# Stacking the split parts of K and Q on every sixth partition instead of on 16 neighbouring ones

### What does this kernel compute?

```python
def attn(inputs):                      # inputs = layernorm(x)
    q = einsum('bsd,hde->bhse', inputs, W_q) + b_q
    k = einsum('bsd,hde->bhse', inputs, W_k) + b_k
    v = einsum('bsd,hde->bhse', inputs, W_v) + b_v
    scores = einsum('bhse,bhte->bhst', q, k) / sqrt(16)
    scores = where(causal, scores, -inf)
    wv = einsum('bhst,bhte->bshe', softmax(scores), v)
    return wv @ W_o.T + b_o

def ffn(x):                            # w = int weights / 127
    return (silu(x @ wg.T) * (x @ wu.T)) @ wd.T

x = x + layernorm(attn(layernorm(x)))
x = x + layernorm(ffn(layernorm(x)))
```

### What does the change do?

Block r of a stack goes to partitions r, r + 6, r + 12, ... r + 90 instead of 16r to 16r + 15. K and Q are permuted alike, so each product of the contraction is still formed. Bytes, number of copies, their sources, their order and every wait stay the same, and so do the matmuls.

```diff
@@ stack_rows
             stack, parts = ((k_stack, part_k), (q_stack, part_q))[side]
             no = kq_no(X, m) * 2 + side + 1
             engine.wait_ge(*((p0_done, no), (p1_done, no), (p2_done[X], m * 2 + side + 1))[part])
-            engine.dma_start(stack[r * HD:(r + 1) * HD, X, m * MH:(m + 1) * MH, :], parts[:, X, m, part, :])\
+            engine.dma_start(stack[r:TERM_ROWS:len(Q_TERMS), X, m * MH:(m + 1) * MH, :], parts[:, X, m, part, :])\
                   .then_inc(stacked[STACKER.get((X, m, side, r), "sync")][X][m], 16)
```

### What does the profiler show before the change?

One profiled execution on the slowest core, in us unless ns is written; L12 is line 12 of the kernel. 1 busy time (PEld: TensorE's weight loads), 2 busy tenths in 40 slices (PEclk: granted clock), 3 DMA queues, 4 the chain that ended last, 5 costly groups with the idle time before them and its releaser, 6 DMA issues.

```text
span 141.1 us, 3232 instructions; the slowest of 8 cores (134.7 to 141.1 us)
## 1 busy us (share of the span) xinstructions
PE 116.2 (82%) x1030; PEld 78.1 (55%) x1030; DVE 91.2 (65%) x272; ACT 83.6 (59%) x171; POOL 60.3 (43%) x156
## 2 busy tenths in 40 slices
PE   3966992009998999998999999999999699899930
PEld 1334971006674676635555545546577379799920
DVE  1858731009178959889669987966005639989963
ACT  3053879000557537746999999979786542556230
POOL 8400774402287933742605025027017805492180
PEclk9999999555699999999999999999999999999998
DMA  3989899999024874996810000000000000000013
GB/s 100 207 214 201 152 119 130 115 129 100 18 68 85 145 120 98 148 248 178 228 48 6 1 0 6 1 5 1 1 7 0 0 5 2 0 5 0 0 37 111
DMA packets 12682, 10.71 MB, mean 76 GB/s; under 512 B 1885, under 2 KB 12602, under 8 KB 12666
## 3 DMA queue, kind: packets, MB, share of 16 engines
q1 hardware_dynamic: 12538, 10.25, 39.6%
q0 software_dynamic: 128, 0.26, 1.6%
HBM read 5.12 MB, written 0.52 MB: 40 GB/s over the span
## 4 chain that ended last, share of the span: by engine, by line
PE 36%; DVE 10%; ACT 7%; issue 5%; POOL 4%; DMA 2%; POOLq 0%; SPq 0%; DVEq 0%; ACTq 0%
PE psum L1189 8%; PE psum L1300 7%; PE psum L1279 6%; ACT probs L1066 6%; PE psum L1259 5%; DVE junk L901 2%; PE psum L1178 2%; PE psum L1326 2%; DMA q_stack<-max_t 2%; POOL rstd L738 2%; DVE stats L835 2%; ACT probs_b L1066 1%; DVE prod L967 1%; DVE half_tanh L961 1%; DVE attn L849 1%
## 5 line engine op out<-in xcount | busy, mean ns | idle before, releaser
L901 DVE CUSTOM_DVE_ANT_0 junk<-psum,mask 128x256 bf16<-128x256 f32 (+1 forms) x64 | 49.2, 817 | 20.2 <-PE psum L1259 19.4
L1066 ACT ACTIVATE probs<-psum 128x512 f32<-128x512 f32 x64 | 34.8, 631 | 5.3 <-PE psum L1279 4.6
L1259 PE MATMUL psum<-k_stack,q_stack 96*128 96x512 bf16 (+1 forms) x96 | 25.1, 361 | 9.3 <-DMA k_stack<-part_k 8.4
L1279 PE MATMUL psum<-q_stack,k_stack 99*128 99x256 bf16 (+3 forms) x192 | 23.3, 247 | 1.2 <-DMA q_stack<-max_t 0.6
L1279 PEld LDWEIGHTS psum<-q_stack,k_stack 99*128 99x128 bf16 x192 | 15.0, 97 | 10.9 <-DVE row_max L901 2.0
L1300 PE MATMUL psum<-probs,v_all 128*32 128x256 f32 (+2 forms) x320 | 16.9, 340 | 0.0
L738 POOL TENSOR_TENSOR rstd<-var_eps,neg_half 128x1 f32<-128x1 f32 (+1 forms) x16 | 9.7, 606 | 16.5 <-DVE neg_mean L845 13.0
L1259 PEld LDWEIGHTS psum<-k_stack,q_stack 96*128 96x128 bf16 x96 | 7.6, 100 | 16.2 <-issue 9.5
L797 POOL TENSOR_SCALAR_AFFINE_SELECT probs<-probs 128x256 f32<-128x256 f32 x24 | 9.2, 416 | 14.3 <-ACT probs L1066 14.3
L781 POOL CAST max_part<-row_max 128x4 bf16<-128x4 f32 (+2 forms) x14 | 2.6, 189 | 27.4 <-DVE row_max L901 27.3
L1300 PEld LDWEIGHTS psum<-probs,v_all 128*32 128x32 f32 x320 | 9.0, 109 | 6.0 <-issue 2.0
(11 more groups left out here) (136 smaller groups left out, 223.9 us busy)
## 6 DMA issues: line engine op xcount, KB each, us to landing
k_stack<-part_k SPq DMA_DIRECT2D x24, 128.0 KB, 4.4
q_stack<-part_q SPq DMA_DIRECT2D x20, 64.0 KB, 4.0
x_in<-in_x_keys SPq DMA_DIRECT2D x4, 256.0 KB, 5.4
w_int<-in_wg SPq DMA_DIRECT2D x4, 192.0 KB, 3.2
w_int<-in_wu SPq DMA_DIRECT2D x4, 192.0 KB, 2.9
w_int<-in_wd SPq DMA_DIRECT2D x6, 128.0 KB, 2.7
x<-in_x_own SPq DMA_DIRECT2D x1, 512.0 KB, 12.3
out<-attn SPq DMA_DIRECT2D x4, 128.0 KB, 1.8
```

Source lines behind the costliest of these rows:

```text
L901: nc.vector.tensor_tensor_reduce(out=junk[:, at % 2, 0:n], in0=scores, in1=mask[:, S - n:], scale=1.0, scalar=MASKED, op0=ALU.add, op1=ALU ...
L1066: nc.scalar.activation(prob_unit(X, g, q, hh)[:, 0:columns(X, q)], banks("st", *a)[0][:, 0:columns(X, q)], ACT.Exp, scale=HD ** -0.5)\
L1259: ins = nc.tensor.matmul(bank[half][:, 0:width], q_stack[0:TERM_ROWS, X, h, t * P:(t + 1) * P], k_stack[0:TERM_ROWS, half, h, 0:width], st ...
L1279: ins = nc.tensor.matmul(to[:, at:at + n], k_stack[0:SCORE_ROWS, j // KT, g * GROUP + h, (j % KT) * P:(j % KT + 1) * P], q_stack[0:SCORE_R ...
```

### How long did it take before?

| what | before |
|---|---|
| measured time, median of 3 runs | 144.71 us (144.7 to 144.89) |
| span of the profiled execution, slowest core (6) | 141.1 us |
| spans of the 8 cores | 134.7 to 141.1 us |
| TensorE matmul busy | 116.2 us (82%) |
| VectorE busy | 91.2 us (65%) |
| ScalarE busy | 83.6 us (59%) |
| GpSimd busy | 60.3 us (43%) |
| queue q1 (SyncE's copies), share of 16 DMA engines | 39.6% |

### Faster or slower?

The kernel now needs 3.6% less time.

The kernel takes 138.82 us (138.3 to 139.44) against 144.71 us (144.69 to 145.01): 5.9 us less. The ratio is 0.9638 with a 95% interval of 0.9559 to 0.9718, so it is faster. In some executions the four cores of one die run longer at a lower clock, and ratios here leave these out, so they are not exactly the quotient of the medians.

What follows compares the result with a forecast made beforehand. The prediction took the stacking copies before the first scores, slowed by writes to 16 neighbouring partitions, as the bound. Slowest core's end near 135.4 us plus 3.6 us gave 139.0 us (144.7 less 5.7), range 136.8 to 142.3.

Steps and rivals of the forecast that it cites:

- the later copies: Copies for the second half: may give a little more, but no long wait hangs on them; no size given.
- about 185 GB/s: Stacking copies before the first scores: spreading the writes over 96 partitions raises the rate from about 122 GB/s to this.
- The start of the scores: First scores on TensorE: all cores start between 25 and 26.5 us; core 6 started at 31.5 us before.
- a stretch of 13 us: Copying from 18 to 31.5 us: shrinks by about 4.5 to 6 us, at most the 8.4 us wait.
- kept one to one: From first scores to end: cores 0 and 6 showed a 6.0 us earlier start with a 6.4 us earlier end.
- the forecast end of 135.4 us: End of the slowest core, with all cores starting their scores between 25 and 26.5 us.
- the addition of 3.6 us: Difference between profiled span and measured time, added to the slowest core's end to give 139.0 us.
- The way to the other side: Stacking copies: reading side or piece handling limits; 10% less rate, scores 1.4 us later, 146.1 us; slower had chance 0.07.

### Why was the prediction right, and where its sum was wrong?

**The main cause.** Writing a copy's 16 rows to 16 neighbouring partitions was slow by itself: behind the finished kernel, 1 MB in such copies took 12.3 us, and with the rows two partitions apart 6.9 us. In the kernel this held back the start of the attention: TensorE's first scores waited up to 8.4 us for the copies in a core, and after the change up to 1.4 us. With the change made for the first half's copies alone the kernel took 138.43 us, as much as with all of it (138.82 us); for the second half's alone it took 144.23 us, no gain (a ratio of 0.9979 to 1.029 to the kernel before on the same chip). Either of these two mixes up the rows of the halves and gives another output, but with the same instructions and bytes. So the later copies, to which the prediction gave little, gave nothing that could be measured.

**What bounds the stage.** The prediction held the copying itself to be the bound, since the DMA engines were busy throughout and moved only 117 to 128 GB/s, and it expected about 185 GB/s from spreading the rows. Right, and a little low for the slowest core: core 6 moved 123 GB/s between 18 and 24 us before and 199 GB/s after. The other cores moved 142 to 185 before and 177 to 204 after, so core 6 shows the largest gain.

**Why spreading helps.** The prediction said only that 16 neighbours are too close together. Width is not what counts: in the same bursts behind the finished kernel, rows three apart, over 46 partitions, took 9.7 to 10.0 us for 1 MB, and rows two apart, over 31 partitions, took 6.9 to 7.0 us; four, six, seven and eight apart took 6.8 to 7.6 us. The time follows how many of the 16 rows meet on one write port: four, then three, then two.

The Trainium skill's page "SBUF — State Buffer", section "Door 1: The DMA port swizzle", has the map by which these counts are made: bits 4 to 2 and bit 6 of the partition number choose one of 16 ports, so that eight partitions share each. By that map the rows of a copy fall four on a port at distance one, at most three at distance three, and at most two at the other distances tried, and the trace agrees: 12.3, 9.7 to 10.0, and 6.8 to 7.6 us. The page counts the ports that a transfer reaches and gives about 27 GB/s for each; distances two and three both reach 8 ports and yet took 6.9 and 10.0 us, so here the fullest port decides. Two rows more on it, 128 KB, cost 12.28 - 6.91 = 5.4 us, about 24 GB/s.

In the kernel the six blocks of a stack fill partitions 0 to 95 in every layout that was run, so over all of them each partition, and so each port, receives the same bytes before and after. What the change removes is that the rows of one copy meet. With the blocks interleaved in pairs, 31 partitions for a copy and at most two rows on a port, the kernel took 138.52 us, as much as with the change.

**The start of the scores.** Forecast at 25 to 26.5 us in all cores; it came at 22.6 to 24.8 us, so the copies gave somewhat more than forecast. In the slowest core the start moved from 31.5 to 24.7 us, 6.8 us. The prediction let a stretch of 13 us shrink with the rate of all bytes in it. The scores need only twelve copies, though, the first eight of SyncE and four of GpSimd, and the last of these was issued at nearly the same time in a late and an early core. The issue of that copy (the first of four in its line) and the times from issue to landing of the K copies, before, core 6 and then core 0:

```profile
19.62 2.73 SPq L655 DMA_DIRECT2D k_stack<-part_k  x4
...
DMA to landing us min/median/max: 3.3/4.4/11.8
```

```profile
19.66 2.73 SPq L655 DMA_DIRECT2D k_stack<-part_k  x4
...
DMA to landing us min/median/max: 3.3/4.3/5.7
```

The longest landing is that of the last needed copy: 19.6 + 11.8 = 31.4 us in core 6 and 19.7 + 5.7 = 25.4 us in core 0, where the scores then start. In the eight cores of before it took 5.7 to 11.8 us, with the change 2.3 to 4.8 us. In core 6 after the change:

```profile
DMA to landing us min/median/max: 2.2/2.5/4.7
```

Copies issued behind it, for the other eight heads, are in flight with it. With those alone left on neighbouring rows, in the one execution traced, it again took 4.2 to 9.1 us. Why one needed copy lands so much later in some cores than in others, with the same instructions, is open.

**From the start to the end.** The prediction took a gain at the start to be kept one to one, from two cores of before: a start 6.0 us earlier went with an end 6.4 us earlier. This is a step whose size was off. In core 6 a start 6.8 us earlier gave an end only 4.8 us earlier. Of the 2.0 us lost, 1.8 lie behind the last scores: before, the end came 141.1 - 96.1 = 45.0 us after the last scores began, and after the change 136.3 - 89.5 = 46.8 us. Core 2 of after still took 132.8 - 87.8 = 45.0 us. The two differ in TensorE's clock. Core 6 of after by stretches (stretch, its length, busy us with count of PE, PEld, DVE, ACT, POOL, then PEclk, DMA share, GB/s):

```profile
103.00:106.00 3.00, 2.05 (x34) 1.12 (x26) 2.24 (x12) 1.79 (x4) 2.56 (x6) 1.00 0.00 0
106.00:110.00 4.00, 3.47 (x14) 2.63 (x15) 0.93 (x4) 1.58 (x4) 0.14 (x1) 0.73 0.01 4
110.00:115.00 5.00, 5.00 (x35) 4.68 (x34) 3.77 (x15) 0.92 (x2) 2.02 (x5) 0.87 0.01 2
```

and core 2 of after:

```profile
103.00:106.00 3.00, 1.53 (x10) 0.95 (x11) 1.30 (x9) 1.82 (x6) 1.24 (x4) 1.00 0.00 0
106.00:110.00 4.00, 4.00 (x27) 3.66 (x27) 2.99 (x12) 0.96 (x3) 1.29 (x3) 1.00 0.02 4
110.00:115.00 5.00, 4.70 (x39) 4.38 (x37) 4.62 (x13) 2.20 (x6) 2.26 (x4) 1.00 0.01 2
```

Both have a gap on TensorE about 103 to 106 us. In core 6 the granted clock then averages 0.73 and 0.87 of 2.4 GHz, so for part of these stretches it stood at the lower level, 1.2 GHz; in core 2 it stayed at 2.4 GHz. In cores 0 and 1 it is 0.50 from 106 to 110 us, the lower level throughout. Of the eight cores before, only core 7 had this (the end 46.7 us after the last scores); after, cores 0, 1, 3 and 6 have it (46.8 to 47.8 us), and the other four need 45.0 or 45.1 us. An early start is not needed for it: with only the second half's copies spread, six of eight cores had the fall and needed 46.8 to 48.1 us, among them two whose scores started at 29.2 and 29.6 us. What decides it was not tried. Nor is the loss of 2.0 us a property of the change: it compares one traced execution of each kernel, and that of before was a short one, as the next paragraph shows.

**Span to measured time.** The prediction added 3.6 us, the measured median less the span of the one profiled execution. That was no fixed cost: in every run whose spans are known, before or after the change, the measured time is 1.9 to 2.0 us above the slowest core's span. By that, the profiled execution of before was one of about 143.1 us (an estimate, 141.1 + 2.0), shorter than the 144.7 us that was typical, in which the slowest core must have needed about 142.7 us. Between typical executions the slowest core's span then fell from about 142.7 to 136.9 us, 5.8 us. So the forecast end of 135.4 us was 1.5 us too early against the 136.9 us of the median run, and the addition of 3.6 us was 1.7 us too large; the two nearly cancel, and 139.0 us lies 0.2 us from the 138.82 us measured. That it came so close was luck; the direction and the cause of the gain were not.

**The way to the other side.** The prediction's strongest counter-case was that the reading side or the handling of pieces sets the rate, and that a distance of six between the rows spreads the copies worse over the DMA engines and costs 10% of the rate. With source, bytes and piece length fixed, the destination rows alone changed the time of 1 MB by a factor of 1.8, and rows six apart took 6.9 us with 128 KB copies where neighbouring ones took 12.3 us, so it falls.

### What carries over to other kernels?

When a copy writes few partitions of on-chip memory and its transfer holds something up, look at the DMA share beside the GB/s: engines busy throughout at little over half of the rate that they reach elsewhere in the same trace point at the destination. Choose the rows so that no more than two of 16 share a write port (one row on each was not tried); interleaving blocks in pairs was enough here, and wider was no better, while interleaving in threes was worse than in pairs when measured alone. Look at when the last copy that the waiting engine needs was issued and when it landed, and at what is issued behind it. Where such rows are only a contraction axis, permuting both operands alike cost the matmuls nothing here (379 ns in the median before and after). And take the distance between span and measured time from the same execution.

### What was not expected of the hardware?

- Three rows on a port cost much more than two: 1 MB took 9.7 to 10.0 us against 6.8 to 7.6 us, and four took 12.3 us, about 2.7 us for each row of 64 KB, whether the copies were of 128 or 256 KB.
- A copy can be delayed by those issued behind it. With the needed eight heads' copies spread and the other eight heads', issued later, left on neighbouring rows, the last needed copy landed 4.2 to 9.1 us after its issue in the one execution traced, against 2.3 to 4.8 us with all spread, and one core waited 5.9 us for it.
- The same copy, issued at 18.8 to 20.3 us in every core of the kernel before, landed after 5.7 us in one core and 11.8 us in another.
- Cores that run the same instructions ended between 130.9 and 136.3 us, and part of it is a fall of the clock to 1.2 GHz about 106 us, behind a gap on TensorE that other cores passed at 2.4 GHz; those with the fall needed 1.8 to 2.8 us more from their last scores to the end.
